# Down projections of the shared blocks as three fp32r passes over split rows, and shared blocks placed over the run

## The chip, the cores and the metric

The kernel runs on one core of one Trainium2 chip. The metric is the time of one execution in microseconds (us); lower is better. On the core, TensorE (PE) does the matmuls, VectorE (DVE), ScalarE (ACT) and GpSimd (POOL) do the rest, and SyncE (SP) issues most transfers. Each engine works off its own list of instructions strictly in the order in which the program wrote them, and engines wait for one another by semaphores.

## The reference, cut to what matters

```python
x = u                                          # 8 batches, 512 positions, 128 features
x = x + 0.5 * ffn(layernorm(x))
x = x + mixer(layernorm(x))                    # a state-space mixer (Mamba form), unchanged here
x = x + 0.5 * ffn(layernorm(x))

def ffn(xf):
    probs = softmax(xf @ router_w + router_b)
    tw, ti = top_k(probs, 8); tw = tw / sum(tw)
    routed = sum over 64 experts e of  cw_e * (silu(xf @ w1[e] + b1[e]) @ w2[e] + b2[e])   # cw_e: tw where ti == e
    shared = sum over 2 experts of  silu(xf @ sw1 + sb1) @ sw2 + sb2                       # 256 hidden channels each
    return routed + shared
```

All of it is float32. The 64 routed experts are computed densely: a gate `cw_e` that is zero for most positions multiplies the hidden values.

## The kernel before, in words

**Runs and blocks.** The ffn of one batch is a *run*. There are 16: before and after the mixer, for 8 batches (`RUNS`, runs 0 to 15). A run has 20 *blocks* of 128 hidden channels: blocks 0 to 3 are the shared experts, blocks 4 to 19 the routed ones (four experts each). The program counts *slots* n from 0 to 319, one block per slot, and every engine's list is written by one loop over the slots. *Place* means the position of a block within its run, 0 to 19; before the change block and place are the same number.

**One block.** PE's `up(n)` (L378 to L380) makes 128 x 512 hidden values in one of three PSUM banks `up_ps`, as three fp32r matmuls: high part of the weights by high part of the input, high by low, low by high. ACT's `block(n)` (L549) applies Silu: for a routed block in place in PSUM, for a shared one into a row of `hidden` in SBUF (a ring of six). DVE's `gated(n)` (L719) multiplies a routed block by its gates and writes the row of `hidden`; a shared block has no step on DVE. PE's `down(n)`, `LAG` = 3 slots later (one more at place 0), multiplies the row by `w2` in plain fp32 (L392) and adds into `acc_ps`; the compiler issues such an fp32 matmul as two instructions. `up(n + 3)` reuses the bank and so waits for the gate (or the Silu) of block n. Two fp32r matmuls for `b2` (L398, L399) go into the same sum once a run.

**Router.** For each run a chain of small steps makes the gates: statistics (DVE), `r_rstd` and `r_shift` (POOL), `r_xn` (ACT L555), transposes on PE (L360), `r_xT` and `xn_hi` (ACT), `xn_lo` (POOL), logits, exponential, top 8, `cwq` (POOL), transposes `cwT` (PE L360), and `weights` (ACT L581). SP then writes `weights` to DRAM (`rows_out`, L312) and reads them back once for each routed block, spread over partitions (`gate_in`, L320, ring of four); the first routed block of a run waits for both. At which slot, relative to the run's start, each step stands is a table: `ROUTER` for the router (one column for run 0, one named "alone" for runs 1, 2 and 15, and three for the rest by r mod 3), `RT` for what all runs share.

**Mixer.** Eight mixers, one per batch, start every 30 slots from slot 31 (`MT`, `Z_AT`, `CHAN_AT`). So 60 slots, three runs and two mixers, repeat: a mixer starts at place 1 of a run with r mod 3 = 0 and at place 11 of a run with r mod 3 = 1. Each has two stretches on ACT with table loads and exponentials (slots 10 and 18 of the mixer). PSUM banks a, b, c, d are shared by mixer and router steps, handed on by semaphores: DVE's `y` step (L886, L888) reads bank d, and the next `z_fill` into d (L434) waits for that.

**Start.** `w1_hi` is copied by ACT and `w1_lo` subtracted by DVE or POOL in five chunks (L671, L899) before the first blocks.

Of the kernel before, what the change touches and what calls it, by code (L numbers as in the profile page):

```python
# [51 lines left out]
B2_AT = SHARED + 4  # L52
# [26 lines left out]
MT = dict(stats=-6, moments=-6, rstd=-6, xn=-4, xnT=-1, xT_lo=-2, neg_abs=7, exp=10, softplus=10, time=10, sums=18,
     taps=[1, 2, 2], conv_silu=4, seg_rhs=[13, 17, 18, 18], seg=[17, 18, 18, 19], decays=18, pre=20, mix=21,  # L80
     main=23, y=23, state_dec=22, yT=27, rms=27, out=28)


WT = dict(hi=[-15, -13, -13, -9, -9], lo=[-14, -12, -12, -8, -8], b2=0, b2_lo=1, mixer=9, mixer_lo=10)
# [132 lines left out]
def tensors(nc, ctx):  # L217
# [10 lines left out]
    m.w2 = sb("w2", [P, BLOCKS * P])  # L228
    m.small = sb("small", [P, N_SMALL])
# [885 lines left out]
```

## Time and profile before

| what | value |
|---|---|
| median of the runs (3) | 720.51 us (720.39 to 721.6) |
| the profiled execution, its time | 720.33 us |
| the profiled execution, its span | 718.6 us |
| PE busy | 699.0 us (97%), 3024 matmul instructions |
| ACT busy | 465.5 us (65%) |
| DVE busy | 443.4 us (62%) |
| POOL busy | 268.6 us (37%) |
| DMA engines, queue q1 | 32.0% |

The span runs from the first to the last instruction of one execution; its time is 1.7 us longer. A matmul's duration in the profile contains its fill and drain, which overlap with its neighbours, so the time that a matmul takes from PE is the distance between the *starts* of neighbouring instructions and not its duration. The start of a matmul that follows an fp32 matmul is recorded some 0.4 us before its data move. "DVE hidden L719" means the group on DVE at line 719 that writes `hidden`.

### The profile page before, as it was taken

To read this page: it belongs to the slowest core of one execution; us is meant where nothing else is said; L and a number is where in the kernel's file an instruction comes from. 1 tells how busy PE (TensorE), PEld (TensorE's weight loads), DVE (VectorE), ACT (ScalarE), POOL (GpSimd) and SP (SyncE) were. 2 spreads that over 40 slices of the span, in tenths; PEclk is the share of its full clock that TensorE was granted. 3 is DMA by queue.
4 is the path that set the end of the run, shared out by engine and by line. 5 is a ranking of instruction groups with operands and counts; after the bars stand their busy time and mean duration, and the time that the engine had idled before them with its cause. 6 is when DMAs were issued, how large, how long until landed. Compare 5 with 4: busy or idle time off the path is not lost.

```text
span 718.6 us, 9932 instructions
## 1 busy us (share of the span) xinstructions
PE 699.0 (97%) x3024; PEld 480.4 (67%) x3024; DVE 443.4 (62%) x1194; ACT 465.5 (65%) x850; POOL 268.6 (37%) x459
## 2 busy tenths in 40 slices
PE   6899999999999999999999999999999999999997
PEld 6566666776677667767766676677667766766664
DVE  3364577569466765775666757667677585653433
ACT  5666686668656866786478558854875687355642
POOL 4221253527440553264315633552345254331200
PEclk8999999999999999999999999999999999999999
DMA  7434233233133222331322233323232232342342
GB/s 301 138 112 147 95 111 125 67 104 113 62 113 96 88 89 82 117 125 59 126 73 88 95 104 103 110 76 109 69 115 76 101 111 87 103 139 89 125 162 101
DMA packets 40644, 77.36 MB, mean 108 GB/s; under 512 B 4752, under 2 KB 4880, under 8 KB 40208
## 3 DMA queue, kind: packets, MB, share of 16 engines
q1 hardware_dynamic: 40304, 76.44, 32.0%
q8 instruction: 25, 0.41, 0.2%
q10 hardware_dynamic: 288, 0.29, 0.2%
q14 instruction: 27, 0.22, 0.1%
HBM read 72.51 MB, written 4.19 MB: 107 GB/s over the span
## 4 chain that ended last, share of the span: by engine, by line
PE 87%; ACT 6%; POOL 2%; DVE 2%; DMA 1%; issue 1%; DVEq 0%; POOLq 0%; ACTq 0%
PE acc_ps L392 35%; PE up_ps L379 9%; PE up_ps L378 9%; PE up_ps L380 9%; PE d_ps L517 4%; PE b_ps L360 3%; PE b_ps L414 2%; PE a_ps L499 2%; PE a_ps L508 1%; PE d_ps L513 1%; PE c_ps L483 1%; ACT r_xn L555 1%; ACT up_ps L549 1%; PE c_ps L360 1%; PE c_ps L484 1%
## 5 line engine op out<-in xcount | busy, mean ns | idle before, releaser
L392 PE MATMUL acc_ps<-hidden,w 128*128 128x512 f32 x640 | 325.0, 594 | 0.0
L549 ACT ACTIVATE up_ps<-up_ps,small 128x512 f32<-128x512 f32 x256 | 168.4, 661 | 185.5 <-PE up_ps L380 185.3
L719 DVE TENSOR_TENSOR hidden<-up_ps,gates 128x512 f32<-128x512 f32 x256 | 175.2, 689 | 174.5 <-ACT up_ps L549 161.6
L378 PE MATMUL up_ps<-xn_hi,w_hi 128*128 128x512 f32 x320 | 240.4, 751 | 2.6 <-ACT hidden L549 1.4
L379 PE MATMUL up_ps<-xn_lo,w_hi 128*128 128x512 f32 x320 | 126.6, 396 | 0.0
L380 PE MATMUL up_ps<-xn_hi,w_lo 128*128 128x512 f32 x320 | 126.4, 395 | 0.0
L392 PEld LDWEIGHTS acc_ps<-hidden,w 128*128 128x128 f32 x640 | 110.5, 190 | 23.5 <-issue 8.1
L378 PEld LDWEIGHTS up_ps<-xn_hi,w_hi 128*128 128x128 f32 x320 | 60.8, 190 | 73.8 <-issue 54.6
L379 PEld LDWEIGHTS up_ps<-xn_lo,w_hi 128*128 128x128 f32 x320 | 60.9, 190 | 68.7 <-issue 67.3
L380 PEld LDWEIGHTS up_ps<-xn_hi,w_lo 128*128 128x128 f32 x320 | 60.2, 188 | 14.5
L549 ACT ACTIVATE hidden<-up_ps,small 128x512 f32<-128x512 f32 x64 | 43.3, 686 | 21.9 <-PE up_ps L380 21.2
L1014 POOL TENSOR_SCALAR mean_sq<-sum_sq 128x1 f32<-128x1 f32 x32 | 7.4, 231 | 114.1 <-ACT square L664 113.7
L999 POOL TENSOR_TENSOR dx_after<-tok,dt_after 128x256 f32<-128x256 f32 x24 | 15.1, 627 | 80.2 <-ACT tok L657 80.2
L820 DVE SCALAR_TENSOR_TENSOR gate_chan<-d_ps,small,gate_chan 128x511 f32<-128x511 f32 (+2 forms) x48 | 35.7, 743 | 0.7
L517 PEld LDWEIGHTS d_ps<-dx,mix 128*128 128x128 f32 x256 | 33.6, 191 | 1.7
L987 POOL TENSOR_TENSOR seg_lo<-dA_lo,upto 128x512 fp32r<-128x512 f32 x32 | 33.4, 1044 | 0.0
L985 POOL TENSOR_TENSOR seg_hi<-dA_hi,upto 128x512 fp32r<-128x512 f32 x32 | 33.4, 1043 | 0.0
L517 PE MATMUL d_ps<-dx,mix 128*128 128x64 f32 x256 | 32.0, 268 | 0.0
L940 POOL TENSOR_SCALAR r_var<-r_moments 128x4 f32<-128x4 f32 x16 | 5.1, 316 | 68.6 <-DVE r_moments L738 68.5
L960 POOL TENSOR_TENSOR logits<-logits,peak 128x256 f32<-128x256 f32 x16 | 9.8, 613 | 53.1 <-DVE peak L749 53.1
L956 POOL TENSOR_TENSOR xn_lo<-r_xT,xn_hi 128x512 fp32r<-128x512 f32 x16 | 20.4, 1273 | 23.9 <-ACT xn_hi L570 23.7
L971 POOL TENSOR_TENSOR cwq<-probs,top_inv 128x128 f32<-128x128 f32 x64 | 27.4, 462 | 1.1
(189 smaller groups left out, 1126.3 us busy)
## 6 DMA issues: line engine op xcount, KB each, us to landing
gates<-gate_rows SPq DMA_DIRECT2D x256, 256.0 KB, 3.4
gate_rows<-weights SPq DMA_DIRECT2D x16, 128.0 KB, 2.5
out_x<-x_res SPq DMA_DIRECT2D x8, 256.0 KB, 3.7
x_res<-in_x SPq DMA_DIRECT2D x1, 1536.0 KB, 14.0
w<-in_w SPq DMA_DIRECT2D x1, 1280.0 KB, 10.4
gate_chan<-in_w SPq DMA_DIRECT2D x1, 1024.0 KB, 7.8
x_res<-in_x SPq DMA_DIRECT2D x2, 256.0 KB, 7.2
seg<-in_win SPq DMA_DIRECT2D x1, 386.0 KB, 10.8
```

Source lines behind the costliest of these rows:

```text
L360: last = nc.tensor.transpose(o[:, t * P:(t + 1) * P], tile, m.ident[:, :])
L378: nc.tensor.matmul(o, wh, m.xn_hi[:, r % 2, :], start=True, stop=False)
L379: nc.tensor.matmul(o, wh, m.xn_lo[:, r % 2, :], start=False, stop=False)
L380: nc.tensor.matmul(o, wl, m.xn_hi[:, r % 2, :], start=False, stop=True).then_inc(s["up_ready"], 1)
L392: nc.tensor.matmul(m.acc_ps[:, :], m.w2[:, k * P:(k + 1) * P], m.hidden[:, n % RING, :], start=k == 0, stop=k == BLOCKS - 1).then_inc(s["d ...
L517: last = nc.tensor.matmul(d_ps[:, h * HD:(h + 1) * HD], m.mix[:, t % 2, h, :], m.dx[:, t % 2, h * HD:(h + 1) * HD], start=True, stop=True)
L549: nc.scalar.activation(o if is_routed(n) else m.hidden[:, n % RING, :], o, ACT.Silu, bias=m.small[:, C_B1 + block_of(n):C_B1 + block_of(n) ...
L719: nc.vector.tensor_tensor(m.hidden[:, n % RING, :], m.up_ps[n % UP_BANKS][:, :], m.gates[:, g % GATE_RING, :], ALU.mult).then_inc(s["gated ...
L820: nc.vector.scalar_tensor_tensor(m.chan[:, c, back:], m.bank[bank][:, 0:SEQ - back], m.conv_w[:, c, TAPS - 1 - back:TAPS - back], m.chan[: ...
L971: last = nc.gpsimd.tensor_tensor(m.cwq[:, p, t, :, :].rearrange("p u (q j) -> p u q j", q=EPB), m.probs[:, p, t, :].rearrange("p (j q) -> ...
L985: nc.gpsimd.tensor_tensor(m.seg_hi[:, t, :, :], m.dA_hi[:, t, :].bitcast(F32).unsqueeze(2).to_broadcast([P, NH, P]), upto, ALU.mult)
L987: nc.gpsimd.tensor_tensor(m.seg_lo[:, t, :, :], m.dA_lo[:, t, :].bitcast(F32).unsqueeze(2).to_broadcast([P, NH, P]), upto, ALU.mult).then_ ...
```

## The change

1. **Split down projections.** From run 1 on, a shared block's `down` is three fp32r matmuls instead of one fp32 matmul: `w2_hi` by `h_hi`, `w2_lo` by `h_hi`, `w2_hi` by `h_lo`. That is 15 runs by 4 blocks = 60 blocks. Run 0 keeps fp32.
2. **The split itself.** For such a block ACT applies Silu twice: once into `h_hi` (rounded to fp32r, SBUF), once in place in PSUM. DVE's new `h_lo(n)` subtracts the one from the other. `up(n + 3)` waits for it. The down stands `SPLIT_LAG` = 4 slots behind. `w2_hi` (ACT, slot 8) and `w2_lo` (DVE, slot 9) are made once.
3. **Places.** Shared blocks no longer stand at places 0 to 3, except in run 0, but at 0, 4, 7, 9 (r mod 3 = 0), at 3, 7, 15, 16 (1) and at 0, 4, 16, 17 (2). Routed blocks fill the rest, so the first routed block of a run stands at place 1, 0 or 1 instead of 4.
4. **Room.** `r_xn` and `r_xT` have one buffer instead of two, `seg_hi` and `seg_lo` three instead of four, with waits to match.
5. **Tables.** Many entries of `ROUTER`, `MT`, `Z_AT` and `CHAN_AT` are other numbers; `b2` stands one place later.

```diff
-RT = dict(rows_out=0, ffn_y=23, ffn_yT=24, store=35)
+RT = dict(rows_out=0, ffn_y=23, ffn_yT=24, store=33)
...
+SHARED_AT = [[0, 4, 7, 9], [3, 7, 15, 16], [0, 4, 16, 17]]
+B2_AT = 9
+SPLIT_LAG = 4
...
+def order_of(r):
+    at = range(SHARED) if r == 0 else SHARED_AT[r % 3]
+    shared, routed = iter(range(SHARED)), iter(range(SHARED, BLOCKS))
+    return [next(shared if place in at else routed) for place in range(BLOCKS)]
...
+def is_split(n):
+    return n >= BLOCKS and not is_routed(n)
+def down_slot(n):
+    return n + (SPLIT_LAG if is_split(n) else LAG) + (place_of(n) == 0)
...
+            elif is_split(back):
+                pe.wait_ge(*done(s["h_lo"], nth_split(back)))
...
+            pe.wait_ge(*done(s["h_lo"], nth_split(n)))
+            nc.tensor.matmul(m.acc_ps[:, :], m.w2_hi[:, w], m.h_hi[:, i, :], start=first, stop=False)
+            nc.tensor.matmul(m.acc_ps[:, :], m.w2_lo[:, w], m.h_hi[:, i, :], start=False, stop=False)
+            nc.tensor.matmul(m.acc_ps[:, :], m.w2_hi[:, w], m.h_lo[:, i, :], start=False, stop=last
+                             ).then_inc(s["down_done"], 1)
...
+        if is_split(n):
+            nc.scalar.activation(m.h_hi[:, nth_split(n) % PART_RING, :], o, ACT.Silu, bias=bias)
+        nc.scalar.activation(o if is_routed(n) or is_split(n) else m.hidden[:, n % RING, :], o, ACT.Silu, bias=bias
                              ).then_inc(s["silu_done"], 1)
...
+    def h_lo(n):
+        i = nth_split(n)
+        dve.wait_ge(*parts_freed(s, i))
+        dve.wait_ge(*done(s["silu_done"], n))
+        nc.vector.tensor_tensor(m.h_lo[:, i % PART_RING, :], m.up_ps[n % UP_BANKS][:, :],
+                                m.h_hi[:, i % PART_RING, :].bitcast(F32), ALU.subtract).then_inc(s["h_lo"], 1)
```

Of the tables, the entries that the prediction speaks of: `cwT` of the column "alone" goes from -1 to -2; `xnT` of the column r mod 3 = 2 from -26 to -25 (which is place 15 instead of 14 of the run with r mod 3 = 0 ahead of it); the first entry of `Z_AT`, the fill of bank d, from 3 to 2; `logits` of run 0 from -7 to -11, ahead of a `w1_lo`.

**PE, run 3 (r mod 3 = 0), places 14 and 15**, from the last of the mixer's channel fills on. `acc_ps<-hidden` is a down, `b_ps<-ident,r_xn` are the router's transposes for run 5. Before:

```order
L444 MATMUL a_ps<-xT_hi,wc_lo 128x512
L360 MATMUL b_ps<-ident,r_xn 128x128 x4
L392 MATMUL acc_ps<-hidden,w2 128x512
L378 MATMUL up0_ps<-xn_hi,w1_hi 128x512
L379 MATMUL up0_ps<-xn_lo,w1_hi 128x512
```

After:

```order
L518 MATMUL a_ps<-xT_hi,wc_lo 128x512
L466 MATMUL acc_ps<-hidden,w2 128x512
L439 MATMUL up0_ps<-xn_hi,w1_hi 128x512
L440 MATMUL up0_ps<-xn_lo,w1_hi 128x512
L441 MATMUL up0_ps<-xn_hi,w1_lo 128x512
L419 MATMUL b_ps<-ident,r_xn 128x128 x4
```

The transposes stand behind one down and one up more.

**DVE, run 3, places 0 to 2.** `xT_lo`, `mix`, `state`, `y_in`, `y` are the mixer's, `hidden<-up,gates` is `gated`. Before:

```order
L839 TENSOR_TENSOR xT_lo<-a_ps,xT_hi 128x512
L854 TENSOR_TENSOR cb_mask<-tok,upto 128x128
L857 TENSOR_TENSOR mix<-seg,cb_mask 128x512
L738 BN_AGGR r_moments<-r_stats 128x2 x4
L765 TENSOR_TENSOR weights_r<-weights,weights_r 64x512
L867 TENSOR_TENSOR state<-state_dec,a_ps 128x256
L886 TENSOR_TENSOR y_in<-d_ps,decay 128x256
L888 TENSOR_TENSOR y<-skip,d_ps 128x256
```

After:

```order
L935 TENSOR_TENSOR xT_lo<-a_ps,xT_hi 128x512
L829 BN_STATS r_stats<-x_res 128x6 x4
L815 TENSOR_TENSOR h_lo<-up0_ps,h_hi 128x512
L950 TENSOR_TENSOR cb_mask<-tok,upto 128x128
L953 TENSOR_TENSOR mix<-seg,cb_mask 128x512
L808 TENSOR_TENSOR hidden<-up1_ps,gates 128x512
L861 TENSOR_TENSOR weights_r<-weights,weights_r 64x512
L808 TENSOR_TENSOR hidden<-up2_ps,gates 128x512
L963 TENSOR_TENSOR state<-state_dec,a_ps 128x256
L982 TENSOR_TENSOR y_in<-d_ps,decay 128x256
L984 TENSOR_TENSOR y<-skip,d_ps 128x256
```

Two gated blocks, which wait for their gates, now stand ahead of the `y` that frees bank d.

**DVE, run 0, ahead of the first block.** `w1_lo` is the low part of a chunk of weights, `peak` the row maximum on the way to the gates. Before:

```order
L738 BN_AGGR r_moments<-r_stats 128x2 x4
L899 TENSOR_TENSOR w1_lo<-gate_chan,w1_hi 128x512 x3
L744 TENSOR_TENSOR logits<-b_ps,rows 128x256
L749 TENSOR_REDUCE peak<-logits 128x4
L753 MAX top<-probs 128x8 x4
```

After:

```order
L834 BN_AGGR r_moments<-r_stats 128x2 x4
L995 TENSOR_TENSOR w1_lo<-gate_chan,w1_hi 128x512 x2
L840 TENSOR_TENSOR logits<-b_ps,rows 128x256
L995 TENSOR_TENSOR w1_lo<-gate_chan,w1_hi 128x512
L845 TENSOR_REDUCE peak<-logits 128x4
L849 MAX top<-probs 128x8 x4
```

The third `w1_lo` moved in between `logits` and `peak`.

## Rows read from the trace of the kernel before

**Rows 1.** The page, parts 1 and 2: busy time, and clock in 40 slices
```profile
PE 699.0 (97%) x3024; PEld 480.4 (67%) x3024; DVE 443.4 (62%) x1194; ACT 465.5 (65%) x850; POOL 268.6 (37%) x459
...
PEclk8999999999999999999999999999999999999999
```

**Rows 2.** Waits of PE: who for whom, total us, times, longest us
```profile
PE b_ps L360 <- ACT r_xn L555: 9.1, 5, 3.6
PE b_ps L360 <- POOL cwq L971: 1.5, 2, 1.2
```

**Rows 3.** Timeline of PE, an undisturbed slot: start us, us, instruction
```profile
660.26 1.02 PE L392 MATMUL acc_ps<-hidden,w 128*128 128x512 f32 x2
660.72 0.79 PE L378 MATMUL up_ps<-xn_hi,w_hi 128*128 128x512 f32 x1
661.35 0.40 PE L379 MATMUL up_ps<-xn_lo,w_hi 128*128 128x512 f32 x1
...
661.82 1.02 PE L392 MATMUL acc_ps<-hidden,w 128*128 128x512 f32 x2
```

**Rows 4.** Timeline of PE: fp32r into acc_ps, then fp32r into up_ps
```profile
666.02 0.39 PE L399 MATMUL acc_ps<-weights_r,b_lo 128*128 128x512 f32 x1
666.25 0.40 PE L378 MATMUL up_ps<-xn_hi,w_hi 128*128 128x512 f32 x1
```

**Rows 5.** The page, part 5: ACT's Silu and DVE's gating
```profile
L549 ACT ACTIVATE up_ps<-up_ps,small 128x512 f32<-128x512 f32 x256 | 168.4, 661 | 185.5 <-PE up_ps L380 185.3
L719 DVE TENSOR_TENSOR hidden<-up_ps,gates 128x512 f32<-128x512 f32 x256 | 175.2, 689 | 174.5 <-ACT up_ps L549 161.6
```

**Rows 6.** Timeline at the start: DVE's low parts, POOL's xn_lo
```profile
10.21 0.69 DVE L899 TENSOR_TENSOR w_lo<-gate_chan,w_hi 128x512 fp32r<-128x512 f32 x1 [1.90 <-ACT w_hi L671]
...
12.20 1.27 POOL L956 TENSOR_TENSOR xn_lo<-r_xT,xn_hi 128x512 fp32r<-128x512 f32 x1
...
12.67 1.34 DVE L899 TENSOR_TENSOR w_lo<-gate_chan,w_hi 128x512 fp32r<-128x512 f32 x1 [1.78 <-ACT w_hi L671]
```

**Rows 7.** The page, part 6: transfers, us from issue to landing
```profile
gates<-gate_rows SPq DMA_DIRECT2D x256, 256.0 KB, 3.4
```

**Rows 8.** Timeline at the start of run 1: gates issued; up(23)
```profile
52.92 2.46 SPq L320 DMA_DIRECT2D gates<-gate_rows  x4
...
55.45 0.39 PE L379 MATMUL up_ps<-xn_lo,w_hi 128*128 128x512 f32 x1
```

**Rows 9.** Timeline in run 3, place 14: transposes wait for r_xn
```profile
166.27 1.65 ACT L555 ACTIVATE r_xn<-x_res,r_shift,r_rstd 128x128 f32<-128x128 f32 x4
166.32 0.40 PE L444 MATMUL a_ps<-xT_hi,wc_lo 128*128 128x512 f32 x1
...
168.07 0.63 PE L360 MATMUL b_ps<-ident,r_xn 128*128 128x128 f32 x4 [1.35 <-ACT r_xn L555]
```

**Rows 10.** Timeline at the start of run 6 (r mod 3 = 0)
```profile
273.86 10.00 SPq L320 DMA_DIRECT2D gates<-gate_rows  x5
...
275.72 0.69 DVE L765 TENSOR_TENSOR weights_r<-weights,weights_r 64x512 fp32r<-64x512 f32 x1
...
278.77 0.42 DVE L867 TENSOR_TENSOR state<-state_dec,a_ps 128x256 f32<-128x256 f32 x1 [2.37 <-POOL state_dec L1008]
...
279.68 0.41 DVE L888 TENSOR_TENSOR y<-skip,d_ps 128x256 f32<-128x256 f32 x1
...
281.05 0.28 PE L434 MATMUL d_ps<-wz_hi,xT_hi 128*128 128x260 f32 x1
```

**Rows 11.** Timeline at the start of run 7 (r mod 3 = 1)
```profile
325.87 0.69 ACT L549 ACTIVATE hidden<-up_ps,small 128x512 f32<-128x512 f32 x1
325.88 0.29 DVE L854 TENSOR_TENSOR cb_mask<-tok,upto 128x128 f32<-128x128 f32 x1 [6.05 <-ACT tok L657]
...
326.21 0.98 DVE L857 TENSOR_TENSOR mix<-seg,cb_mask 128x512 f32<-128x512 f32 x1
...
328.31 1.00 PE L517 MATMUL d_ps<-dx,mix 128*128 128x64 f32 x8
```

More of the change, by code:

```diff
@@ L74 @@
 TILE_SLOTS = 4
-Z_AT, Z_BANK = [3, 4, 7, 6], "daac"
+Z_AT, Z_BANK = [2, 4, 8, 7], "daac"
 Z_ORDER = [0, 1, 3, 2]
-CHAN_AT, CHAN_BANK = [7, 10, 12, 13], "dcda"
+CHAN_AT, CHAN_BANK = [6, 10, 12, 13], "dcda"
 SEG_BANK = "cdac"
[L79 to L84, printed above, removed]
+MT = dict(stats=-6, moments=-6, rstd=-6, xn=-4, xnT=-1, xT_lo=-2, neg_abs=9, exp=10, softplus=10, time=10, sums=18,
+     taps=[1, 2, 2], conv_silu=4, seg_rhs=[14, 16, 16, 16], seg=[15, 18, 18, 19], decays=18, pre=20, mix=21,
+     main=23, y=23, state_dec=21, yT=27, rms=27, out=28)
+SHARED_AT = [[0, 4, 7, 9], [3, 7, 15, 16], [0, 4, 16, 17]]
+B2_AT = 9
+SPLIT_LAG = 4
+HI_AT = -2
+LO_AT = 0
+WT = dict(hi=[-15, -13, -13, -9, -9], lo=[-14, -12, -12, -8, -8], b2=0, b2_lo=1, w2=8, w2_lo=9, mixer=9, mixer_lo=10)
 LO_ENGINE = ["dve", "dve", "pool", "dve", "pool"]
@@ L228, in tensors @@
     m.w2 = sb("w2", [P, BLOCKS * P])
+    m.w2_hi, m.w2_lo = sb("w2_hi", [P, SHARED * P], F32R), sb("w2_lo", [P, SHARED * P], F32R)
     m.small = sb("small", [P, N_SMALL])
@@ L247, in tensors @@
     m.hidden = sb("hidden", [P, RING, SEQ])
+    m.h_hi, m.h_lo = sb("h_hi", [P, PART_RING, SEQ], F32R), sb("h_lo", [P, PART_RING, SEQ], F32R)
     m.ffn_y = sb("ffn_y", [P, SEQ])
@@ L404, in router @@
             pe.wait_ge(*done(s["r_xn"], r))
-            transposed(b_ps, [m.r_xn[:, r % 2, t, :] for t in range(TPB)], s["b_ready"])
+            transposed(b_ps, [m.r_xn[:, t, :] for t in range(TPB)], s["b_ready"])
             if r == 0:
@@ L671, in w1_hi, with w2_hi @@
         nc.scalar.activation(m.w1_hi[:, w], m.w1_raw[:, w], ACT.Copy).then_inc(s["w1_hi"], 1)
+    def w2_hi():
+        act.wait_ge(s["w2_in"], 16)
+        nc.scalar.activation(m.w2_hi[:, :], m.w2[:, 0:SHARED * P], ACT.Copy).then_inc(s["w2_hi"], 1)
     def b2_hi():
@@ L696, in scalar_program @@
                 w1_hi(c)
+        if n == WT["w2"]:
+            w2_hi()
         if n == WT["b2"]:
@@ L918, in vector_program @@
             gated(n)
+        if 0 <= n < SLOTS and is_split(n):
+            h_lo(n)
         for c in range(BLOCKS // W1_CHUNK):
@@ L921, in vector_program @@
                 w1_lo(c)
+        if n == WT["w2_lo"]:
+            dve.wait_ge(*done(s["w2_hi"], 0))
+            nc.vector.tensor_tensor(m.w2_lo[:, :], m.w2[:, 0:SHARED * P], m.w2_hi[:, :].bitcast(F32), ALU.subtract
+                                    ).then_inc(s["w2_lo"], 1)
         if n == WT["b2_lo"]:
```

118 lines of the change are left out of this document (77 added, 41 removed).

## The prediction

> **What bounds the kernel now.** I read the page's busy line first. PE is busy 97% of the span, ACT 65%, DVE 62% [rows 1], so PE is the suspect; its granted clock is full in all slices after the first two or so [rows 1]. Busy PE is not yet bound PE, since matmul durations overlap, so next I read the distances between starts. In an undisturbed slot a down starts at 660.26 and the next at 661.82 [rows 3]: 1.56 us for three fp32r matmuls and one fp32 one, the same in most slots without mixer work. Then PE's waits: the longest group is 9.1 us in 5 waits for `r_xn`, of which one, 3.6, is the start [rows 2]; the next is 1.5. So PE is a stream with few holes. What PE no longer has to do comes off the time, unless a new wait opens. Everything is therefore costed in PE's stream, and the other engines by how close they come to making PE wait.
>
> **Part 1, three fp32r passes for one fp32 matmul.** An fp32r pass into `acc_ps` starts at 666.02 and its successor at 666.25 [rows 4]: 0.23 us, and L379's neighbours show the same. The fp32 down takes what is left of the slot: 1.56 - 3 x 0.233 = 0.86 us [rows 3]. The new down takes 3 x 0.233 = 0.70. Saving 0.16 x 60 = **9.6 us**. The pass is measured in the same bank, of the same size, between the same neighbours, so the bounds are near: 0.23 to 0.24 a pass, 9 to 10 us.
>
> First the row: back-to-back fp32r passes of 512 columns start 0.23 us apart [rows 4]. The Trainium skill (TensorE: Matmul & The Clock Gate, section Back-to-back issue gap) puts sustained matmuls of 512 columns at about 131 ns each; a split down would by that be 0.39 us, the saving 28 us and the time some 18 us below my sum. By that rule, the trace disagrees: 0.23 us stands in hundreds of places. It is a rival below.
>
> **Part 2, the second Silu and `h_lo`.** 60 Silus of 0.66 us and 60 subtractions, priced like the gating at 0.69 [rows 5], come to 40 and 41 us on engines with a third of their time idle. `h_lo` reads PSUM and SBUF as the gating does, so 0.69 is the nearest row. What hides them: `up(n + 3)` comes three slots after `up(n)`, in slots without mixer work 4.7 us [rows 3], of which the up itself takes 0.7; Silu, Silu and `h_lo` take 0.66 + 0.66 + 0.69 = 2.0 [rows 5] of the 4.0 that are left. Slots with mixer work are longer. So nothing is lost at most places. If the cover is gone, each pays up to 1.35 us (last rival). `w2_hi` and `w2_lo`, once, and the fuller DVE of run 0: 0 to 1, I take 0.5.
>
> **Part 3, the `r_xn` wait goes.** In four runs PE comes to the transposes at 166.32 + 0.23 = 166.55 and starts them at 168.07, since ACT finishes `r_xn` at 166.27 + 1.65 = 167.92 [rows 9]: 1.5 us each (the four further waits of [rows 2]; the 1.35 in the row leaves out the drain). Moved one slot down, the transposes stand behind one down (0.86) and one up (0.70) more, and slots 11 to 14 give PE two split downs more (+1.40) and one plain down less (-0.86). PE arrives at 166.55 + 1.56 + 0.54 = 168.65. ACT may be some 0.45 later, an estimate: two thirds of the 0.66 of the extra Silu at place 9, two slots ahead of its table load: 168.4. So the wait ends before PE comes; what is late next is PE's own stream. Gain 4 x 1.5 = 6.0, less 0.4 for the thin margin: **5.6 us**. Bounds: 0 (ACT late by 1.5 or more) to 6.
>
> **Part 4, the gates are needed earlier.** From `weights` to the first gates is a chain of two transfers that no engine shortens; gates land 3.4 us after issue [rows 7].
> - *Run 1* (first routed block at place 0, was 4). Gates are issued at 52.92 [rows 8]; `cwT` is one slot earlier (-1.56) and lands them at 52.92 - 1.56 + 3.4 = 54.76. Gating 0.69 and 0.15 of hand-over, as from 167.92 to 168.07 [rows 9]: 55.6. `up(23)` moves data from 55.22 (L379 at 55.45, less 0.23). Loss **0.3 us** (0 to 0.8).
> - *Runs 3, 6, 9, 12* (r mod 3 = 0, `cwT` unmoved). In run 6 gates are issued at 273.86 [rows 10] and land at 277.26. DVE, now at the gating of place 1, stands until then, and behind it in its list wait `weights_r` 0.69, the gating of place 2 0.69, and `state`, `y_in`, `y`, which take 1.32 from the start of `state` to the end of `y` (278.77 to 280.09) [rows 10]. 277.3 + 0.69 + 0.69 + 0.69 = 279.4; + 1.32 = 280.7, and with 0.1 of hand-over bank d is free at 280.8. PE comes to the fill of bank d at 281.05 before [rows 10]; after, less one down (-0.86), the cheaper one (-0.16), one up (-0.70, the fill stands a slot earlier) and plus one split down (+0.70): 280.03. PE waits 0.75, and the same in four runs: **3.0 us** (0 to 5).
> - *Runs 4, 7, 10, 13* (r mod 3 = 1). Three gatings now stand on DVE ahead of `cb_mask` and `mix`. The third waits for the Silu that ends at 326.56, so `cb_mask` starts at 327.35 instead of 325.88, and `mix`, which ended 1.31 later, at 328.66 or, at 0.69 instead of 0.98, at 328.4; PE needs it at 328.31 [rows 11]. 0.1 to 0.4 each, I take 0.3: **1.2 us**.
> - Runs with r mod 3 = 2 and run 15: the gates land before `up` of place 4 by over 0.4 us by the same sum. Nothing.
>
> **Part 5, the start.** `peak` now waits for a third `w1_lo` behind `logits`. Ahead of the first Silus stands the exponential that waits for `peak`, and PE waits for those Silus, so it comes through whole. One `w1_lo` took 0.69, one 1.34 beside POOL's `xn_lo` (12.20 to 13.47) [rows 6]. In its new place POOL has nothing to run but what waits for `peak`: 0.69, at most 1.34. I take **0.7 us**.
>
> The row shows that slow `w1_lo`. The Trainium skill (SBUF — State Buffer, section Who interferes with whom) says that a DVE instruction with two SBUF inputs contends with a GpSimd one that reads SBUF, and one with at most one SBUF input does not; by this `h_lo`, which reads one operand from PSUM, keeps its price beside POOL, while a price of 1.34 for each would put 39 us more on DVE.
>
> Single buffers and the ring of three cost nothing: each waits for a PE or POOL step several slots back.
>
> **The sum**, against the profiled execution's 720.33 us (0.2 below the median): -9.6 - 5.6 + 0.5 + 0.3 + 3.0 + 1.2 + 0.7 = -9.5, so **710.8 us**.
>
> **The rivals.**
> - *No new wait binds* (DVE is let go earlier, because it is PE's earlier arrival that I over-estimate). -9.6 - 5.6 + 0.7 gives 705.8. For it: idle DVE and ACT time of a third [rows 1]; the margins in part 4 are under 1 us. Against: the transfer chain is fixed.
> - *More of the same waits.* Each of the 12 run starts within the mixers' time loses a further 0.35, which is half of what I found at four of them: 715. For it: all steps behind a gating on DVE were not followed one by one.
> - *ACT's table-load stretches become the bound: slower than before.* There are 16 (two per mixer), `r_xn` at 166.27 ends one, with no idle time ahead of it [rows 9]. If the extra work ahead of each, one Silu or a Silu and an `h_lo`, comes out whole, PE loses 16 x 0.66 = 10.6 to 16 x 1.35 = 21.6: 721 to 732, taken as 725. It decides from (720.3 - 710.8) / 16 = 0.6 us a stretch on. Against: only four of the stretches show a wait now, and its transposes are moved.
> - *The change doesn't do what it says*: three passes with three weight loads cost what fp32 costs. 710.8 + 9.6 = 720.4. Against [rows 4].
> - *A pass of 131 ns*: 60 x (0.86 - 0.39) = 28 instead of 9.6, 692. Against [rows 4], and PE would then wait elsewhere.
>
> **How the numbers follow.** Forecast 710.8 (708 to 713): 0.48. No new wait 705.8: 0.20. More waits 715 (up to 719): 0.19. ACT-bound 725: 0.08. No saving 720.4: 0.04. The 131 ns: 0.01. The range, 8 in 10, is 705 to 717: it leaves out the last three (0.13), the part of "more waits" above 717 (0.03) and what falls short of 705 (0.04). A measurement here tells 0.2% (1.4 us) from no change. Faster by more than that: 0.48 + 0.20 + 0.18 + 0.01 = 0.87; within: 0.01 + 0.04 = 0.05; slower: 0.08.
>
> **What would show it.** Step 1: 60 x 3 new instructions into `acc_ps` with starts 0.23 apart, a slot with one plain and one split down 0.70 longer than before. Step 2: `up` waits for `h_lo` absent or under 1 us in all; `h_lo` 0.69. Step 3: one long `r_xn` wait (the start) instead of five. Step 4: PE waits at the fill of bank d, 0.7 us, four times, with DVE's `y` as releaser, and DVE idle on the gates' transfer there. Step 5: the first Silu 0.7 later. The prediction is wrong if PE's holes grow elsewhere, above all behind the exponentials.

## The result, and the profile after

The changed kernel takes 715.37 us in the median (714.47 to 716.01, 4 runs) beside 721.0 of the kernel before (4 runs): ratio 0.992, 95% interval [0.990, 0.994]. The forecast was 710.8 with a range of 705 to 717. Faster, as forecast, but by 5.6 us and not 9.5: inside the range, 4.6 us above the time that was forecast. The profiled execution took 716.01 us with a span of 714.3, against 718.6 before: 4.3 less. The times below are set against this execution where rows are compared, and against medians where kernels are.

The page of the changed kernel, parts 1 and 2 (busy time, and clock in 40 slices; [rows 1] before):

```profile
PE 695.5 (97%) x3084; PEld 491.7 (69%) x3084; DVE 481.9 (67%) x1255; ACT 500.5 (70%) x911; POOL 266.9 (37%) x459
...
PEclk9899999999999999999999999999999999999999
```

PE is as busy as before, with 60 matmul records more; ACT and DVE carry 35 and 38 us more. Part 5 of the same page has the two new steps (as in [rows 5]: busy us, mean ns, then idle time ahead of them and what ended it):

```profile
L815 DVE TENSOR_TENSOR h_lo<-up_ps,h_hi 128x512 fp32r<-128x512 f32 x60 | 41.3, 689 | 34.4 <-ACT up_ps L629 29.7
L628 ACT ACTIVATE h_hi<-up_ps,small 128x512 fp32r<-128x512 f32 x60 | 41.3, 688 | 30.3 <-PE up_ps L441 29.3
```

Who PE waits for, after (us in total, times, longest; [rows 2] before):

```profile
PE b_ps L419 <- ACT r_xn L634: 3.3, 1, 3.3
...
PE a_ps L419 <- DVEq L977: 2.2, 4, 0.5
...
PE d_ps L592 <- DVE mix L953: 1.2, 4, 0.3
...
PE up_ps L439 <- DVE hidden L808: 1.0, 2, 0.5
PE b_ps L419 <- ACTq L651: 0.7, 3, 0.3
```

The five waits for `r_xn` are one, that of the start. In their place stand four small groups that were not there: `xn` transposes into bank a that wait for DVE's `x_res` (L977 hands the bank on), `mix`, two gatings in run 1, and transposes that wait for ACT to hand on bank b (L651). This view counts only time after a matmul's modelled end. Below, the time *lost* at a place is the distance between two starts less that of the same pair where nothing waits; for the first of these groups it is 0.70 where the view has 0.5. Added up over the run (losses of 0.06 us and more), it was 24.2 us before and is 28.6 after.

The new passes, run 9 (start, us, instruction), to be set beside [rows 3] and [rows 4]:

```profile
412.79 0.40 PE L458 MATMUL acc_ps<-h_hi,w_lo 128*128 128x512 f32 x1
413.03 0.40 PE L459 MATMUL acc_ps<-h_lo,w_hi 128*128 128x512 f32 x1
413.26 0.39 PE L439 MATMUL up_ps<-xn_hi,w_hi 128*128 128x512 f32 x1
```

They start 0.23 to 0.24 apart, as the forecast had it. Then where did 4 us go? Following the start of `up`'s second matmul through both executions (the first one's is recorded early behind an fp32 matmul), the changed kernel is 1.4 us *behind* at slot 20, 2.9 behind at slot 24, still 0.2 behind at slot 120, 0.9 ahead at slot 180, and 4.3 ahead at the end. So the steady part gains, by 1.1 to 1.9 us per 60 slots, while the start and run 1 lose.

### The profile page after: what moved, and what is told of

Its sections match the earlier page's. It is cut to its first block, busy times and chain, and to the rows that moved or that the text cites. A ratio compares the mean times of both kernels' runs of the same rounds, so it can differ in the third digit from the quotient of the medians.

```text
span 714.3 us, 10278 instructions
## 1 busy us (share of the span) xinstructions
PE 695.5 (97%) x3084; PEld 491.7 (69%) x3084; DVE 481.9 (67%) x1255; ACT 500.5 (70%) x911; POOL 266.9 (37%) x459
## 4 chain that ended last, share of the span: by engine, by line
PE 65%; ACT 16%; DVE 9%; issue 4%; POOL 4%; DMA 2%; DVEq 0%; SPq 0%; POOLq 0%; ACTq 0%
PE acc_ps L466 22%; PE up_ps L439 7%; PE up_ps L440 7%; PE up_ps L441 7%; ACT up_ps L629 4%; PE d_ps L592 3%; DVE hidden L808 3%; PE b_ps L419 2%; DVE gate_chan L916 2%; PE b_ps L488 1%; PE acc_ps L457 1%; PE acc_ps L458 1%; PE acc_ps L459 1%; ACT xn L634 1%; ACT gate_chan L729 1%
## 5 line engine op out<-in xcount | busy, mean ns | idle before, releaser
L629 ACT ACTIVATE up_ps<-up_ps,small 128x512 f32<-128x512 f32 x316 | 206.3, 658 | 129.1 <-PE up_ps L441 126.4
L466 PE MATMUL acc_ps<-hidden,w 128*128 128x512 f32 x520 | 266.6, 597 | 0.0
L439 PE MATMUL up_ps<-xn_hi,w_hi 128*128 128x512 f32 x320 | 225.0, 703 | 3.4 <-ACT hidden L629 2.2
L466 PEld LDWEIGHTS acc_ps<-hidden,w 128*128 128x128 f32 x520 | 91.3, 191 | 18.4 <-issue 4.6
L815 DVE TENSOR_TENSOR h_lo<-up_ps,h_hi 128x512 fp32r<-128x512 f32 x60 | 41.3, 689 | 34.4 <-ACT up_ps L629 29.7
L628 ACT ACTIVATE h_hi<-up_ps,small 128x512 fp32r<-128x512 f32 x60 | 41.3, 688 | 30.3 <-PE up_ps L441 29.3
L634 ACT ACTIVATE r_xn<-x_res,r_shift,r_rstd 128x128 f32<-128x128 f32 x64 | 26.4, 494 | 7.5 <-POOL r_shift L1049 7.4
L1042 POOL TENSOR_SCALAR r_var<-r_moments 128x4 f32<-128x4 f32 x16 | 3.1, 193 | 71.3 <-DVE r_moments L834 71.2
```

The lines of the kernel that those rows point to most:

```text
L439: nc.tensor.matmul(o, wh, m.xn_hi[:, r % 2, :], start=True, stop=False)
L466: nc.tensor.matmul(m.acc_ps[:, :], m.w2[:, w], m.hidden[:, n % RING, :], start=first, stop=last).then_inc(s["down_done"], 1)
L628: nc.scalar.activation(m.h_hi[:, nth_split(n) % PART_RING, :], o, ACT.Silu, bias=bias)
L629: nc.scalar.activation(o if is_routed(n) or is_split(n) else m.hidden[:, n % RING, :], o, ACT.Silu, bias=bias).then_inc(s["silu_done"], 1)
L634: last = nc.scalar.activation(o[:, t, :], m.x[:, b, t * D:(t + 1) * D], ACT.Identity, bias=shift[:, t:t + 1], scale=rstd[:, t:t + 1])
L815: nc.vector.tensor_tensor(m.h_lo[:, i % PART_RING, :], m.up_ps[n % UP_BANKS][:, :], m.h_hi[:, i % PART_RING, :].bitcast(F32), ALU.subtract ...
```

## The experiments

Each kernel ran four or five times beside the kernel before on the same chip, whose median was 720.7 to 721.1. The changed kernel, run again so, gave 715.37 (714.46 to 715.9).

> The changed kernel itself, beside the next two on the same chip: 715.4 us (714.5 to 716.0).

### What the split is worth

Every down in plain fp32 again. With this go the second Silu, `h_lo` and the lag of 4 (it is 3 again); places and tables are as changed:

```diff
 def is_split(n):
-    return n >= BLOCKS and not is_routed(n)
+    return False
```

> The changed kernel (715.4 us) with every down back in plain fp32; places and tables stay as changed. Theory (PE's stream: 0.16 us for each of 60 blocks): 715.4 + 9.6 = 725.0, less at most 1 us of holes that close because ACT and DVE have 60 steps less each: 724 to 725. Rival A (the split saved less than 0.16 a block, which is where the missing 4 us of the forecast went): 715.4 + 5 = 720.5. Rival B (the second Silu and h_lo cost PE time at many places, so that without them holes of 3 us or more close): 722 or less with fewer PE waits behind ACT and DVE. The trace tells A from B: A has slots 0.16 apart missing, B has holes missing.

Measured 725.10 us, ratio 1.0056 [1.0043, 1.0068] to the kernel before. The split is worth 725.10 - 715.37 = 9.7 us, known to about 1 us, since the runs of each kernel spread over 1.4 us. The time lost in waits is the same without it and with it (28.1 and 28.6). Both rivals fall: the term of 9.6 was right, and nothing that could be seen was taken back from it. The other half of this number is that the new places and tables *with plain downs* are 4.1 us slower than the kernel before. My terms for them were -5.6 + 0.3 + 3.0 + 1.2 + 0.7 = -0.4. That is where the missing 4 us are, and they are there with a lag of 3 too.

A fourth pass in each of the 60 downs:

```diff
+            nc.tensor.matmul(m.acc_ps[:, :], m.w2_lo[:, w], m.h_lo[:, i, :], start=False, stop=False)
             nc.tensor.matmul(m.acc_ps[:, :], m.w2_hi[:, w], m.h_lo[:, i, :], start=False, stop=last
```

> The changed kernel (715.4 us) with a fourth pass, w2_lo by h_lo, in each of the 60 split downs; it adds 1/4096 and less of the product, so the sum hardly changes. Theory (PE is the bound nearly everywhere, a pass costs 0.233 us): + 60 x 0.233 = 14.0, less up to 2 us of holes that are filled: 727.5 to 729.4. Rival (the split blocks stand where PE has slack behind DVE and ACT): less than + 8, below 723.5. Rival (a pass of 131 ns, hidden in fill): + 7.9.

Measured 724.65 us: + 9.3, less than the theory's 12 to 14. From the trace of this kernel, run 9:

```profile
416.11 0.39 PE L458 MATMUL acc_ps<-h_hi,w_lo 128*128 128x512 f32 x1
416.35 0.39 PE L459 MATMUL acc_ps<-h_lo,w_lo 128*128 128x512 f32 x1
416.57 0.39 PE L460 MATMUL acc_ps<-h_lo,w_hi 128*128 128x512 f32 x1
```

The pass costs 0.23 us here too, so 14.0 us were added to PE's stream. But the lost time fell from 28.6 to 23.7: among others, the losses at the fill of bank d, at the `cwT` transposes of place 16 and at the mixer's transposes of place 10 went under 0.2 each. So 14.0 - 4.9 = 9.1. The changed kernel has waits whose end is fixed by other engines, and more work on PE disappears into them. A pass of 131 ns, the rival from the Trainium skill (TensorE: Matmul & The Clock Gate, section Back-to-back issue gap), would have given + 7.9 with the losses unchanged; the rows show 0.23 a pass, so by that rule the trace disagrees.

### Is the move of the blocks needed?

The split with all shared blocks at places 0 to 3; the tables `RT`, `ROUTER`, `MT`, `Z_AT` and `CHAN_AT` have all their entries as before the change:

```diff
-SHARED_AT = [[0, 4, 7, 9], [3, 7, 15, 16], [0, 4, 16, 17]]
+SHARED_AT = [[0, 1, 2, 3]] * 3
-PART_RING = 3
+PART_RING = 4
-B2_AT = 9
+B2_AT = SHARED + 4
...
```

> The split without the move: places 0 to 3 for the shared blocks of every run and all tables as before the change, four buffers for h_hi and h_lo instead of three so that place 3 need not wait for the down of place 0; everything else as changed. Against the kernel before (721.0 us). Theory (spreading is needed because four blocks in a row give ACT 1.35 us of Silu in slots of 1.4 us on top of weights, ffn_y and r_xn there, so PE waits about 1 us in each of 15 runs): 721.0 - 9.6 + 15 = 726, and PE waits for h_lo. Rival (a third of ACT and DVE is idle and takes it in): 721.0 - 9.6 = 711.4, better than the changed kernel's 715.4, because no run's first gates are needed before place 4 and the 4 us that places and tables cost (725.1 against 721.0 with plain downs) are saved. Between them (a wait of 0.3 us per run): 716.

Measured 742.33 us (738.69 to 742.68), 21 us slower than the kernel before. The theory's direction held; its loss of 15 us was half of the 31 that came, and its wait for `h_lo` did not come. PE's waits:

```profile
PE b_ps L419 <- ACT r_xn L634: 14.6, 7, 4.4
PE b_ps L419 <- DVEq L867: 7.0, 4, 1.8
PE b_ps L419 <- ACT ffn_y L674: 5.9, 5, 1.8
PE d_ps L592 <- DVE mix L953: 5.1, 4, 1.3
```

No `up` waits for `h_lo`. What waits are the steps that stand on ACT and DVE *behind* the four blocks: `r_xn`, `ffn_y`, `mix`, bank b. Of the first group, the wait of the start and four of 1.5 at place 14 were there before the change. What is new stands nearly all at places 4 to 6: 1.9 to 2.6 ahead of the `r_xn` transposes of six runs, 1.2 to 2.0 ahead of those of `ffn_y`, 1.4 ahead of the matmuls that read `mix`. (The kernel keeps the single buffers and the ring of three of the change, under tables made for more room. What these add was not run apart.) This is the mechanism of the rival that I gave 8% (extra steps ahead of ACT's fixed work come out whole); its place is wherever the blocks stand in a row, and the change avoids it by spreading them. The price of the spreading and its tables, 4.1 us, is small beside it. Whether other tables would hold four blocks in a row was not tried.

### The wait for `r_xn`

```diff
-    2: dict(stats=-29, moments=-29, rstd=-27, xn=-27, xnT=-25, ...
+    2: dict(stats=-29, moments=-29, rstd=-27, xn=-27, xnT=-26, ...
```

> The changed kernel (715.4 us) with the one entry xnT of r mod 3 = 2 back at -26, so the router's transposes stand at place 14 of runs 3, 6, 9, 12 again. Theory (these waits were worth about 1.4 us each, before and now): + 4 x 1.4 = 5.6: 721.0, and 4 waits for r_xn of 1.3 to 1.6 us return. Rival (in the new order PE arrives later or ACT earlier there, so the shift was worth less): 716 to 718, waits under 0.6. Rival (a loss at one run's start is taken back by a later wait): waits return in full but the time rises by under 3.

Measured 717.63 us: + 2.3, not 5.6. PE's waits in it:

```profile
PE b_ps L419 <- ACT r_xn L634: 6.6, 5, 3.4
```

Four waits return, with a loss of 0.90 to 1.00 each, 3.8 in all (before the change it was 1.52 to 1.58 each). And four losses of 0.28 to 0.44 go, 1.5 in all: 3.8 - 1.5 = 2.3. The latter are here, in the changed kernel, run 9, place 16:

```profile
450.07 0.58 ACT L649 ACTIVATE r_xT<-b_ps 128x512 f32<-128x512 f32 x1
...
450.75 0.66 PE L419 MATMUL b_ps<-ident,cwq 128*128 128x128 f32 x4 [0.24 <-ACTq L651]
```

Moved to place 15, the transposes of `r_xn` hold bank b until ACT has copied it to `r_xT`, at 450.65, and the `cwT` transposes of place 16 want the same bank. Four tenths of the gain were given back one slot later, in a bank that the prediction had not followed.

### Run 1

Its gates two slots earlier:

```diff
+STEPS[1].update(cwT=-4)
 for step in STEPS:
```

> The changed kernel (715.4 us) with the step cwT of run 1 alone two slots earlier (-4 for -2), so that its gates are read back 3.1 us earlier. In the changed kernel PE waited 1.07 and 0.65 us in slots 22 and 23 behind gatings. Theory (PE waits for the transfer chain of run 1's gates): those 1.7 us go: 713.7, and no new wait. Rival (DVE or ACT work around slot 22 holds it, not the transfer): under 0.3 gained. Rival (the gain is given back at the next wait of run 2): under 0.8 gained.

Measured 715.62 us, no gain. The losses ahead of `up(23)` and `up(24)` are gone, and in their place stands one at slot 16, ahead of the `cwT` transposes (trace of this kernel, POOL and PE):

```profile
45.51 1.68 POOL L1074 TENSOR_TENSOR cwq<-probs,top_inv 128x128 f32<-128x128 f32 x4
...
47.34 0.63 PE L420 MATMUL b_ps<-ident,cwq 128*128 128x128 f32 x4 [1.98 <-POOL cwq L1074]
```

The whole router chain of run 1 is late, not its last transfer alone. So the other way round, run 1 as run 0:

```diff
-    at = range(SHARED) if r == 0 else SHARED_AT[r % 3]
+    at = range(SHARED) if r <= 1 else SHARED_AT[r % 3]
...
-    return n >= BLOCKS and not is_routed(n)
+    return n >= 2 * BLOCKS and not is_routed(n)
...
-    return nth_shared(n) - SHARED
+    return nth_shared(n) - 2 * SHARED
```

> The changed kernel (715.4 us) with run 1 treated as run 0: its shared blocks at places 0 to 3 and its four downs in plain fp32. So its gates are needed four slots later; four splits are lost. Making the gates two slots earlier had brought nothing, since PE then waited 2.1 us for cwq. Theory (the waits of 1.07 and 0.65 us in slots 22 and 23 are for the transfer of gates alone): - 1.7 + 4 x 0.16 = - 1.1: 714.3. Rival (ACT's work of runs 0 and 1 around slot 22 keeps PE waiting as well): 715.4 or more.

Measured 714.47 us (714.04 to 714.73): - 0.9, as expected. What it removes, in the changed kernel (gates issued; gating; `up(23)`):

```profile
52.78 2.45 SPq L379 DMA_DIRECT2D gates<-gate_rows  x4
...
56.53 0.69 DVE L808 TENSOR_TENSOR hidden<-up_ps,gates 128x512 f32<-128x512 f32 x1 [3.77 <-DMA gates<-gate_rows]
...
57.27 0.50 PE L439 MATMUL up_ps<-xn_hi,w_hi 128*128 128x512 f32 x1 [0.50 <-DVE hidden L808]
```

DVE stands idle 3.8 us on the transfer. Issue to landing is about as in [rows 7]; but the issue was not 1.56 us earlier than in [rows 8], only 0.14, since PE comes to slot 20 later by the 1.4 us of the start. With a loss at `up(24)` as well, run 1 cost 1.5 us. (The 1.07 that the expectations give as a wait contains 0.4 for the early record of a start behind an fp32 matmul.)

### The start

Idle matmuls of ones where PE stood still:

```diff
+        if n == 3:
+            keep_busy(10)
         if 0 <= n < SLOTS:
             up(n)
+        if n == 3:
+            keep_busy(6)
```

> The changed kernel (715.4 us) with idle 128x128 matmuls of ones put where PE stands still at the start: 10 ahead of up(3), where it waited 2.34 us, and 6 ahead of the cwT transposes, where it waited 1.40. In the changed kernel the granted clock was 0.50 from 20 to 26 us, after PE had been busy 2.1 of the 5 us before; in the kernel before the low stretch lay in 10 to 15 us. Theory (PE's idleness from 15 to 20 us brings the low clock, and it costs 1 to 2.5 us): the clock stays at 1.0 from 15 to 26 us, up(5) starts 2.5 us earlier, part of which the wait for the first gates takes back: 713.6 to 714.8. Rival (all of it is taken back by the first gates, since the transfer chain sets slot 6): 715.4 with up(5) earlier and up(7) at the same time. Rival (the low clock comes from something else): no difference in the clock from 20 to 26 us, 715.4 to 716.

Measured 714.87 us in the median (714.0 to 716.03), 714.22 in the profiled execution. By stretches (start:end, length, busy us of PE, PEld, DVE, ACT, POOL, then the granted clock), first the kernel before, then the changed one, then this one:

```profile
10.00:15.00 5.00, 5.00 (x23) 4.81 (x22) 2.88 (x4) 2.96 (x6) 2.55 (x2) 0.50 1.03 427
15.00:20.00 5.00, 2.83 (x10) 1.65 (x9) 3.20 (x23) 4.26 (x8) 3.97 (x7) 0.96 0.30 128
20.00:26.00 6.00, 5.53 (x23) 3.68 (x24) 0.00 (x0) 4.23 (x10) 1.95 (x5) 1.00 0.15 40
```

```profile
10.00:15.00 5.00, 4.79 (x25) 4.47 (x24) 2.58 (x5) 3.25 (x7) 2.57 (x2) 0.71 1.03 429
15.00:20.00 5.00, 2.14 (x9) 1.09 (x7) 3.24 (x24) 4.18 (x8) 3.87 (x7) 0.98 0.30 128
20.00:26.00 6.00, 5.45 (x12) 3.25 (x12) 0.02 (x1) 3.57 (x8) 2.04 (x5) 0.50 0.10 23
```

```profile
15.00:20.00 5.00, 5.00 (x38) 4.65 (x37) 3.20 (x23) 4.42 (x8) 4.02 (x7) 1.00 0.32 135
20.00:26.00 6.00, 6.00 (x28) 4.02 (x28) 0.00 (x0) 4.19 (x9) 1.82 (x5) 1.00 0.16 43
```

In the changed kernel PE was busy 2.1 of 5 us from 15 to 20, and then got a clock of 0.50, which is 1.2 GHz, for 6 us. Kept busy, it got 1.00, which is 2.4 GHz. It is so in each profiled execution: the nine with this start and no idle matmuls have 0.50 or 0.72 from 20 to 26 us, the two with them 1.00. The kernel before had its low stretch earlier, from 10 to 15 us. The Trainium skill (TensorE: Matmul & The Clock Gate, section Part 1: The HAM clock gate) says that the clock is throttled by default and that activity of PE releases it; by that rule, the trace agrees. In the profiled executions `up(5)` starts 3.1 us earlier, the wait for the first gates takes 1.5 of it back at `up(7)`, and 2.0 is left at the end. But the medians differ by 0.5 us with overlapping runs: the changed kernel itself has executions of 714.5 and of 716.0, and the profiled one is of the latter. That an idle PE brings the low clock is shown; what a busy one gains in the median is not resolved.

The router's column of run 0 as before the change, my part 5:

```diff
-    "first": dict(stats=-18, moments=-17, rstd=-17, xn=-17, xnT=-11, xn_hi=-11, logits=-11, peak=-7, ...
+    "first": dict(stats=-19, moments=-15, rstd=-16, xn=-15, xnT=-13, xn_hi=-11, logits=-7, peak=-2, ...
```

> The changed kernel (715.4 us) with the column of run 0 in the router's table as it was before (peak ahead of the third w1_lo, xn and moments in other slots, cwq and rows_out at slot 3). This is my part 5, priced there at 0.7 us. Theory A (the forecast's): first Silu 0.7 us earlier, 714.7. Theory B (from the two traces: the third w1_lo moved peak by 0.1 us only, and what differs is where the low clock falls): first Silu within 0.15 us of the changed kernel, the time between 714.0 and 716.0 whichever way the clock falls. A gain of over 1.0 us with the clock unchanged would speak against both.

Measured 714.57 us (714.22 to 715.86), clock low in 20 to 26 us for a part only (0.72). The median is 0.8 below the changed kernel's, with overlapping runs. But the first Silu starts at 17.85 us, against 17.62 in the changed kernel and 17.54 before: not earlier, so the order was not worth 0.7. That is Theory B, though its 0.15 was a little narrow. In the changed kernel (DVE):

```profile
14.05 0.68 DVE L995 TENSOR_TENSOR w_lo<-gate_chan,w_hi 128x512 fp32r<-128x512 f32 x1
14.65 0.41 DVE L845 TENSOR_REDUCE peak<-logits 128x4 f32<-128x256 f32 x1
```

`peak` starts at 14.65 against 14.56 before. All three `w1_lo` stood ahead of it before the change as well, in the list and in time: `peak` stands behind `logits`, and `logits` stood behind them. The third one only moved from ahead of `logits` to behind.

### Bank a, bank d and `mix`

Two engines stand in a queue here, so first the rows of the changed kernel, run 6, place 0 (PE and DVE):

```profile
270.89 0.61 PE L574 MATMUL a_ps<-wout,yT 128*128 128x128 f32 x4
...
271.34 0.60 PE L419 MATMUL b_ps<-ident,cwq 128*128 128x128 f32 x4
271.69 0.48 PE L439 MATMUL up_ps<-xn_hi,w_hi 128*128 128x512 f32 x1
...
273.18 0.66 PE L419 MATMUL a_ps<-ident,xn 128*128 128x128 f32 x4 [0.54 <-DVEq L977]
```

```profile
272.12 0.68 DVE L808 TENSOR_TENSOR hidden<-up_ps,gates 128x512 f32<-128x512 f32 x1
272.72 0.34 DVE L974 SCALAR_TENSOR_TENSOR x_res<-a_ps,inv_rms,x_res 128x128 f32<-128x128 f32 x1
```

and the kernel before at the same place (PE):

```profile
269.87 0.61 PE L499 MATMUL a_ps<-wout,yT 128*128 128x128 f32 x4
...
270.32 0.60 PE L360 MATMUL b_ps<-ident,cwq 128*128 128x128 f32 x4
270.75 1.02 PE L392 MATMUL acc_ps<-hidden,w 128*128 128x512 f32 x2
...
272.31 0.60 PE L360 MATMUL a_ps<-ident,xn 128*128 128x128 f32 x4
```

Before, a down of 0.86 stood between `cwT` and `up`. The block at place 16 is now a split one, its down comes a slot later, and place 19 has no down left. So PE comes to the `xn` transposes 0.86 earlier behind its own `out` matmuls at L574. DVE's `x_res`, which frees bank a, has a gating ahead of it, as before, and starts 1.83 us behind `out` where it was 1.68. Loss 0.70, in four runs. At place 10 of three runs 0.30 is lost, where it was 0.14 to 0.20 before. By the same missing down, `cwT` and with it the gates come 0.9 us later as seen from `up`.

The empty place is not needed for such a wait. In the kernel with plain downs, place 19 has its down again, and PE still waits there, with a loss of 0.42 in each of the four runs, because `x_res` starts 2.42 us behind `out` (as it did before the change in one of these runs, run 9, with the same 0.42). The group of these waits in that kernel:

```profile
PE a_ps L419 <- DVEq L977: 1.8, 5, 0.7
```

No kernel filled place 19 and left the rest alone, so its share is read from the rows and not shown by a run.

First DVE's order alone (`out_of` is the step `x_res`, with its waits and the release of bank a):

```diff
+        for b, rel in mixers_at(n):
+            if rel == MT["out"]:
+                out_of(b, 0)
         if 0 <= n < SLOTS and is_routed(n):
             gated(n)
```

> The changed kernel (715.4 us) with one reordering on DVE: the mixer's first x_res step of each mixer (slot 28, place 19 of a run with r mod 3 = 2, place 9 of one with r mod 3 = 1) stands ahead of that slot's gating instead of behind it. In the changed kernel PE's transposes of xn into bank a wait 0.70 us at place 0 of runs 3, 6, 9, 12 and 0.30 at place 10 of runs 4, 7, 10. Theory (these waits are DVE's queue: gating 0.69 ahead of x_res 0.33): the waits fall to under 0.2, 4 x 0.5 + 3 x 0.2 = 2.6 us gone: 712.8. Rival (PE then waits for the delayed gating, or at the next wait, the cwT transposes at place 16, for what it gained): under 1 us gained, 714.4 or more. Rival (x_res waits for its own input from PE and POOL, so DVE stands idle ahead of it): slower, 716 to 717.

Measured 715.07 us, - 0.3, less than the runs spread: the rival. The transposes no longer wait at either place (losses of 0.12 and less), but from slot 60 to 80 PE gains nothing, and in the same stretch of run 9 it falls 0.7 back. Trace of this kernel, run 9, DVE's `y` and PE's weight load (PEld) for the fill of bank d:

```profile
419.46 0.41 DVE L987 TENSOR_TENSOR y<-skip,d_ps 128x256 f32<-128x256 f32 x1
...
419.92 0.19 PEld L508 LDWEIGHTS d_ps<-wz_hi,xT_hi 128*128 128x128 f32 x1 [0.32 <-DVE y L987]
```

This is the wait that I had forecast at 0.75 and that the changed kernel showed at 0.3 and less: DVE's `y`, behind two gatings that wait for gates. Its loss is now 0.37 in each of the four runs. It had been covered by the wait for bank a three slots ahead; take that away and it returns. So the next kernel moves the fill as well, and, with `mix_of`, the steps `cb_mask` and `mix` of the mixers that start at place 1:

```diff
-Z_AT, Z_BANK = [2, 4, 8, 7], "daac"
+Z_AT, Z_BANK = [3, 4, 8, 7], "daac"
...
             if rel == MT["out"]:
                 out_of(b, 0)
+            if rel == MT["mix"] and b % 2 == 1:
+                mix_of(b, 0)
```

> The changed kernel (715.4 us) with three small moves on the waits that remained in the steady part. DVE: the mixer's first x_res ahead of that slot's gating (this alone took 1.2 us of waits away and gave 0.7 back at the fill of bank d and behind it); DVE: cb_mask and mix of the first tile of the mixers that start at place 1 ahead of that slot's gating, where PE waited 0.47 us at place 4 of runs 4, 7, 10, 13; the first entry of Z_AT, the fill of bank d, back from 2 to 3. Theory (each of these waits is DVE's queue behind a gating, and nothing fixed stands behind it): 4 x 0.47 + 0.6 + 4 x 0.3 = 3.7 us less: 711.7. Rival (the time is given back at the next fixed point, since the gatings move back by 0.4 to 0.7 us and PE's up waits for them): 714.3 or more. Rival (the fill in place 4 delays what reads bank d next): slower than 715.4.

Measured 710.75 us (710.68 to 712.31), ratio 0.9862 [0.9848, 0.9875]: 4.6 us less than the changed kernel beside it, a microsecond more than the theory gave. Three of the groups of PE's waits that are left in it:

```profile
PE b_ps L419 <- ACT ffn_y L674: 1.3, 2, 0.9
...
PE up_ps L439 <- DVE hidden L808: 0.9, 2, 0.5
PE b_ps L419 <- ACTq L651: 0.7, 3, 0.3
```

The groups for L977 and `mix` are gone. Of the gain, 1.7 us come from slots 60 to 80 and their like (0.3, 0.7, 0.4, 0.4), where the reordering of `x_res` alone had brought nothing, and 3.2 from 80 to 100 and theirs, where `x_res` alone had brought 0.3 in three of the four. The three edits were not run apart from each other, except `x_res`.

### All that gained, together

The last two kernels' edits and the idle matmuls in one:

> All edits that gained, in one kernel: the three moves on DVE and of the fill of bank d (710.75 alone, 4.6 less than the changed kernel beside it), run 1 with its shared blocks at places 0 to 3 and plain (0.9 less), and the idle matmuls at the start (0.5 less in the median, 2.0 in the profiled execution, clock at 1.0 from 15 to 26 us). Theory (the three parts lie in different stretches and add): 710.75 - 0.9 - 0.5 to 2.0 = 707.9 to 709.4. Rival (a start that runs ahead is taken back by the gates or the exponentials of run 2): 709.9 or more.

Measured 709.62 us (709.53 to 709.7, 5 runs), ratio 0.9843 [0.9829, 0.9856]: 5.8 us less than the changed kernel, 11.3 less than before. Without the idle matmuls the parts come to 710.75 - 0.9 = 709.85. The theory's 707.9 to 709.4 was missed by 0.2: of the start little is left. In the profiled execution PE waits twice for a gating, at `up(7)`, for the first gates, and at `up(304)` in run 15 (0.70), where the changed kernel does not wait:

```profile
PE up_ps L439 <- DVE hidden L812: 2.0, 2, 1.3
```

## Why the prediction was right in sign and wrong in size

| term | forecast | measured | by |
|---|---|---|---|
| three passes for one fp32 | -9.6 | -9.7 | plain downs 725.10 |
| second Silu, `h_lo`, `w2` parts | +0.5 | nothing seen | waits; in the -9.7 |
| `r_xn` waits | -5.6 | -2.3 | transposes moved back |
| gates of run 1 | +0.3 | +1.5 | trace; -0.9 with four splits fewer |
| bank d behind `y` | +3.0 | about +0.7 | losses 0.22, 0.30, under 0.15, 0.17 |
| `mix` at place 4 | +1.2 | +1.9 | 4 losses of 0.46 to 0.48 |
| start | +0.7 | +0.5 to +1.4 at slot 20 | the changed kernel and others with its start; clock, not `peak` |
| bank a behind `x_res` | none | +2.8 | 4 x 0.70 + 3 x 0.30, less 0.9 before |

The last column but one is no sum. The two banks, 3.5 as losses, gave back 1.7 in slots 60 to 80 and their like when both were moved; with that, and 0.7 for the start, it comes to -9.7 - 2.3 + 1.5 + 1.7 + 1.9 + 0.7 = -6.2, against the -5.6 of the medians. With all that the reordered kernel gained there and at place 4 and 10, 1.7 + 3.2 in place of 1.7 + 1.9, it comes to -4.9. Closer than this the account does not close. The sign that the prediction named for being wrong, holes of PE that grow elsewhere, is there: the lost time rose from 24.2 to 28.6 us, though not behind the exponentials.

- **Part 1** held (9.7 for 9.6, known to about 1 us), and with it "what would show it", step 1.
- **Part 2** held: `h_lo` takes 672 to 693 ns in all 60 instances, `up` waits 0.2 us for it in all. But the cover is the spreading; in a row, under the tables from before, the same steps cost 31 us (742.33 against the 711.4 that the split alone would give).
- **Part 3** named the right waits, and they went. The term was mis-sized: it priced the removed waits and not what the moved transposes then hold, bank b. In the new order the waits would also have been 0.95 and not 1.5 each; why was not tested.
- **Part 4** is the step that failed. It followed the gates to DVE and bank d, and found a real wait there, but a small one: 0.3 and less for the 0.75 forecast, 0.37 when the wait ahead of it was taken away. It did not follow where the *downs* went. A lag of 4 for blocks at places 16 and 17 empties place 19, PE reaches bank a earlier, and a wait opens that is in none of my terms. By the rows that is how the 0.70 comes about; that the new order brings PE too early to bank a with a lag of 3 as well, and costs 4.1 us even so, the kernel with plain downs shows. The two banks are in series: together they were worth the 1.7 us that moving both gave back, where moving the first alone gave nothing. The second alone was not tried.
- **Run 1** was priced from an issue time that assumed an unchanged start.
- **Part 5** had the wrong mechanism. `peak` stood behind all three `w1_lo` before the change too, and moved by 0.1 us, as did the first Silu. What the start lost goes with the stretch in which the clock was low.
- **The range** held in part by luck: 3.0 us stood in the sum for bank d, which lost 0.7, and so made up for bank a, which was in no term.
- **The rivals.** "More of the same waits", 715, is the time that came, at 0.19; its mechanism, further losses at run starts behind DVE's gatings, is near what the traces show. The rival slower than before did not come true, and the kernel with its blocks in a row shows that its mechanism is real.

## What to carry to other kernels

Price a faster instruction by the distance between starts; that term held within the 1 us that the runs can tell. When a change also moves steps, list for every moved step what it *holds* (a bank, a buffer, a place in a queue) and who wants it in the next two slots, and list for every slot which work has left it: an engine that is let go early meets the next wait. Waits in series hide one another: removing the first one shows nothing until the second is moved too, so a null result of one edit is no evidence that the wait was harmless.

## What was not expected

- **Extra PE work is cheaper than its duration.** 60 passes of 0.233 us cost 9.3 us and not 14.0, because they fill waits with fixed ends; the same number of shorter downs gave the full 9.7.
- **DVE beside POOL.** `cb_mask` (two operands in SBUF) takes 280 to 696 ns. In run 10 it runs beside POOL's `skip`, with two operands in SBUF, and stands in front of the `mix` that PE waits for; alone, in run 6, it is short:

```profile
465.80 0.61 POOL L1110 TENSOR_TENSOR skip<-tok,rows 128x256 f32<-128x256 f32 x1
...
465.86 0.70 DVE L950 TENSOR_TENSOR cb_mask<-tok,upto 128x128 f32<-128x128 f32 x1
466.59 0.69 DVE L953 TENSOR_TENSOR mix<-seg,cb_mask 128x512 f32<-128x512 f32 x1
...
467.43 0.74 PE L592 MATMUL d_ps<-dx,mix 128*128 128x64 f32 x5 [0.31 <-DVE mix L953]
```

```profile
276.51 0.28 DVE L950 TENSOR_TENSOR cb_mask<-tok,upto 128x128 f32<-128x128 f32 x1
```

  It is so at place 4 of all four such runs (679 to 696 ns), and by the rows the 0.42 us more are most of the loss of 0.47, which the forecast had put down to gatings alone. Not every POOL step does this: beside `rstd` on 128x4 values, for its whole length, `cb_mask` took 280 to 283 ns. `h_lo`, with one operand in PSUM, varied by 21 ns in all 60 instances. The Trainium skill (SBUF — State Buffer, section Who interferes with whom) has just this difference between one and two SBUF operands beside GpSimd; by that rule, the trace agrees.
- **Scatter.** The changed kernel's runs spread over 1.4 to 1.5 us, the last kernel's five, in which PE is kept busy and run 1 does not wait for its gates, over 0.17. The granted clock is not all of it. Over the whole execution it was 0.992 in the changed kernel's run of 716.01 and 0.995 in that of 714.47; but keeping PE busy alone did not narrow the spread (714.0 to 716.03), and there the run of 716.03 had 0.997 and that of 714.0 0.998. The cause stays open.
